# First causal attention in blocks of half the queries and four heads, TensorE's order from an estimate of engine times

**Profile.** How to read it: one execution, slowest core, us unless ns; L and a number is a source line. 1 busy time by engine, 2 the same in 40 slices (tenths; PEclk the granted TensorE clock), 3 DMA queues, 4 the chain that set the end, 5 groups by cost and what they waited for, 6 DMA issues and landing times. The chain is left out here.

```text
span 534.9 us, 7984 instructions; the slowest of 8 cores (532.1 to 534.9 us)
## 1 busy us (share of the span) xinstructions
PE 439.7 (82%) x2615; PEld 209.7 (39%) x2615; DVE 343.3 (64%) x945; ACT 305.3 (57%) x562; POOL 200.9 (38%) x242
## 2 busy tenths in 40 slices
PE   1968699999889575999999999958457898865996
PEld 0321133333223362444444444424222544433885
DVE  5499999999400248697566655554787788116664
ACT  2760089999888243446555555535614865854564
POOL 9010016586845110455555555533400110210564
PEclk9976799999999767899999999996975999996898
DMA  5442002222100007100000000000010000000000
GB/s 126 129 108 57 1 1 90 89 90 89 47 0 1 1 1 205 39 1 1 0 2 0 2 0 1 0 2 0 1 39 1 0 2 1 1 2 1 2 1 12
DMA packets 9465, 15.32 MB, mean 29 GB/s; under 512 B 2096, under 2 KB 6576, under 8 KB 9104
## 3 DMA queue, kind: packets, MB, share of 16 engines
q1 hardware_dynamic: 9424, 14.81, 10.2%
HBM read 13.06 MB, written 0.13 MB: 25 GB/s over the span
## 5 line engine op out<-in xcount | busy, mean ns | idle before, releaser
L1085 ACT ACTIVATE prob_attention<-ps 128x512 f32<-128x512 f32 (+1 forms) x224 | 115.0, 593 | 56.6 <-PE ps L1031 56.1
L1585 POOL TENSOR_TENSOR hl_moe<-hidden_moe,hh_moe 128x512 f16<-128x512 f32 (+1 forms) x99 | 98.8, 998 | 100.8 <-ACT hh_moe L1431 99.7
L1431 ACT ACTIVATE hh_moe<-hidden_moe 128x512 f16<-128x512 f32 (+1 forms) x99 | 55.4, 559 | 83.5 <-DVE hidden_moe L1551 81.8
L1551 DVE TENSOR_TENSOR hidden_moe<-ps,gated_moe 128x512 f32<-128x512 f32 (+1 forms) x96 | 57.9, 603 | 62.4 <-DVE gated_moe L1543 48.6
L1006 PE MATMUL ps<-k_stack,q_stack 128*128 128x512 f16 (+3 forms) x304 | 84.1, 358 | 15.0 <-DVE k_stack L1199 3.5
L1031 PE MATMUL ps<-q_stack,k_stack 128*128 128x256 f16 (+3 forms) x352 | 73.1, 302 | 4.0 <-ACT prob_attention L1085 3.2
L1228 POOL TENSOR_SCALAR_AFFINE_SELECT prob_attention<-prob_attention 128x512 f32<-128x512 f32 x48 | 29.5, 635 | 121.9 <-ACT prob_attention L1085 121.9
L1260 PE MATMUL ps<-xl,wh 128*128 128x512 f16 (+1 forms) x198 | 70.9, 358 | 1.9 <-PEq L226 1.7
L1261 PE MATMUL ps<-xh,wl 128*128 128x512 f16 (+1 forms) x198 | 70.8, 358 | 0.0
L1262 PE MATMUL ps<-xh,wh 128*128 128x512 f16 (+1 forms) x198 | 70.5, 356 | 0.0
L1177 DVE TENSOR_REDUCE half_max_attention<-ps 128x1 f32<-128x512 f32 x96 | 62.5, 685 | 1.3 <-PE ps L1006 0.7
(11 more groups left out here) (150 smaller groups left out, 552.8 us busy)
## 6 DMA issues: line engine op xcount, KB each, us to landing
raw_weights_attention<-in_experts SPq DMA_DIRECT2D x11, 576.0 KB, 3.7
w_pick<-in_pick SPq DMA_DIRECT2D x1, 1024.0 KB, 13.8
q_stack<-q_flat SPq DMA_DIRECT2D x16, 64.0 KB, 2.0
w_k_decay<-in_k_decay SPq DMA_DIRECT2D x1, 960.0 KB, 10.3
w_b_wu<-in_b_wu SPq DMA_DIRECT2D x1, 864.0 KB, 6.8
x_first<-in_x SPq DMA_DIRECT2D x2, 256.0 KB, 3.9
x_tok<-in_x_own_order SPq DMA_DIRECT2D x1, 512.0 KB, 15.0
w_b_wq<-in_b_wq SPq DMA_DIRECT2D x1, 512.0 KB, 4.1
```

The lines of the kernel that those rows point to most:

```text
L1085: nc.scalar.activation(prob[:, n % PROBS, h, 0:width], bank(S_BANKS + t % ST_BANKS)[:, 0:width], ACT.Exp, scale=scores.scale).then_inc(exp ...
L1431: nc.scalar.activation(hh[:, u % RING, :], hidden[:, u % RING, :], ACT.Copy).then_inc(high_done, 1)
L1551: nc.vector.tensor_tensor(hidden[:, u % RING, :], turn_bank("P", u)[:, 0:width], gated[:, u % RING, :], ALU.mult)\
L1585: nc.gpsimd.tensor_tensor(hl[:, u % RING, :], hidden[:, u % RING, :], hh[:, u % RING, :], ALU.subtract)\
```

**Starting point.**

| what | us |
|---|---|
| median of 3 runs | 548.27 |
| lowest and highest of them | 537.26, 582.67 |
| the profiled execution's own time | 536.63 |
| its span, slowest core (core 2) | 534.9 |
| spans of all 8 cores | 532.1 to 534.9 |
| busy PE (TensorE matmuls), of that span | 439.7 |
| busy DVE (VectorE) | 343.3 |
| busy ACT (ScalarE) | 305.3 |
| busy POOL (GpSimd) | 200.9 |

**Task.**

```python
def attn_a(x, Wq, bq, Wkd, bkd, Wku, bku, Wo, bo):        # x: 2 x 1024 x 128, 16 heads
    q = (x @ Wq + bq).reshape(B, T, H, D)
    kv_latent = gelu(x @ Wkd + bkd)                       # exact gelu
    kv = (kv_latent[..., :L] + kv_latent[..., L:]) @ Wku + bku
    k = kv[..., :C].reshape(B, T, H, D)
    v = kv[..., C:].reshape(B, T, H, D)
    attn = einsum('bqhd,bkhd->bhqk', q, k) / sqrt(D)
    attn = where(tril(ones((T, T))), attn, -inf)
    attn = softmax(attn, axis=-1)
    out = einsum('bhqk,bkhd->bqhd', attn, v).reshape(B, T, C)
    return out @ Wo + bo

x = x + attn_a(layernorm(x), ...)
x = x + ffn(layernorm(x), ...)
x = x + attn_b(layernorm(x), ...)
x = x + ffn(layernorm(x), ...)
```

**Modification.** The first attention gets a function of its own. A block is now one half of the queries (512) and one group of four heads, eight blocks in all: first the four groups for the first half, then the four for the second. The maxima of a block are turned and written on their own, so there are eight turns and eight times four small DMAs. Products of several narrow pieces are laid side by side in one bank. The result of a block needs one bank, and blocks take turns with two. TensorE's list comes from `mixed_order`: a loop that keeps an estimate of when TensorE, VectorE, ScalarE, GpSimd and the banks are free, and puts next the item that can start first; among those that can start within 0.1 us of it, the one whose engine would run dry soonest. The experts' weights are loaded by pairs, and ScalarE converts a batch at fixed steps, the first two batches ahead of any exponential; GpSimd splits them by pairs.

```diff
-                attention_phase(nc, phase("attention1", scope), CausalScores(w, q_stack, k_stack), w, v_group,
-                                attn_first, bank, later=(later_loaded, len(later)),
-                                aside=(ins["experts"], wh, wl, x_tok))
+                causal_attention(nc, phase("attention1", scope), w, q_stack, k_stack, v_group, attn_first, bank,
+                                 (later_loaded, 16 * (len(later) + 1)), (ins["experts"], wh, wl, x_tok))
...
+def mixed_order(todo, steps, s_banks, st_banks, probs, first_units, transfer, lead):
+    free, exps, values, whole = [], [], [], []
+    maxima, rows, sums = {}, {}, {}
+    keys_done = pe = dve = act = pool = 0.0
+    turn = turned_back = n = i = given = 0
+    blocks = 1 + max(step[0] for step in steps)
+    order = []
+    while True:
+        choices = []
+        if turn in maxima:
+            choices.append((max(pe, bank_free() + HOP, maxima[turn] + HOP), -1.0, ("MT", turn, 0, 0)))
+        if given < len(todo):
+            item, (_, _, costs, needs) = todo[given][0], todo[given]
+            start = max(pe, bank_free() + HOP, keys_done + HOP if needs else 0.0)
+            choices.append((start, dve - start - lead, item))
+        if n < len(steps) and n - probs < len(values) and steps[n][0] in rows:
+            start = max(pe, exps[-st_banks] + HOP if len(exps) >= st_banks else 0.0, rows[steps[n][0]])
+            choices.append((start, act - start, ("ST", n, i, 0)))
+        v = len(values)
+        if v < n and steps[v][0] - 2 < turned_back:
+            b = steps[v][0]
+            start = max(pe, whole[v] + HOP, sums[b - 2] + HOP if b - 2 in sums else 0.0)
+            choices.append((start, (probs - (n - v)) * sum(a for _, a in steps[v][1]), ("PV", v, 0, 0)))
+        if turned_back in sums:
+            choices.append((max(pe, bank_free() + HOP, sums[turned_back] + HOP), 0.4, ("ON", turned_back, 0, 0)))
+        if not choices:
+            return order
+        first = min(start for start, _, _ in choices)
+        start, _, item = min((c for c in choices if c[0] <= first + 0.1), key=lambda c: c[1])
+        order.append(item)
+        kind, a = item[0], item[1]
+        if kind in ("S", "K"):
+            _, last, (on_pe, on_act, on_dve), _ = todo[given]
+            given += 1
+            pe = start + on_pe
+            if kind == "K":
+                act = max(act, pe + HOP) + on_act
+                dve = keys_done = max(dve, act + HOP) + on_dve
+            else:
+                dve = max(dve, pe + HOP) + on_dve
+            free.append(dve)
+            if last:
+                dve += 0.3
+                maxima[a] = dve
...
+        elif kind == "ST":
+            _, banks, _, selections, after = steps[n]
+            pe = start + banks[i][0]
+            act = max(act, pe + HOP, values[n - probs] + HOP if n >= probs else 0.0) + banks[i][1]
+            exps.append(act)
+            i += 1
+            if i == len(banks):
+                if selections:
+                    pool = max(pool, act + HOP) + 0.64 * selections
+                whole.append(pool if selections else act)
+                act += after
...
+class CausalBlocks:
...
-    def units(self):
-        half = KT // 2
+    def blocks(self):
+        return [(half, g) for half in range(2) for g in range(NG)]
+    def columns(self, half):
+        return slice(half * BANK, (half + 1) * BANK)
+    def max_row(self, b):
+        half, g = self.blocks()[b]
+        return [self.q_stack[PITCH1 * h + ROWS1:PITCH1 * h + ROWS1 + 1, g, h, self.columns(half)] for h in range(HG)]
+    def units(self, half):
         units = []
         for h in range(HG):
-            for i in range(half):
-                n = (i + 1) * P
-                ends = [(i, 0, 0), (i + half, BANK, 1)]
-                for some in ([ends] if 2 * n <= BANK else [ends[:1], ends[1:]]):
-                    pieces = [(h, tile, k0, k0 + n, x * n) for x, (tile, k0, _) in enumerate(some)]
-                    places = [2 * tile + part for tile, _, part in some]
-                    units.append((pieces, (h, places, n, ("causal", ALU.add, BANK - n))))
-            for i in range(half, KT):
-                units.append(([(h, i, 0, BANK, 0)], (h, [2 * i], BANK, None)))
+            if half:
+                units += [[(h, i, 0, BANK, 0, False)] for i in range(self.HALF)]
+            for some in ([3], [0, 2]):
+                col, pieces = 0, []
+                for i in some:
+                    n = (i + 1) * P
+                    pieces.append((h, i, half * BANK, n, col, True))
+                    col += n
+                units.append(pieces)
+            if h % 2:
+                units.append([(h - 1, 1, half * BANK, 2 * P, 0, True), (h, 1, half * BANK, 2 * P, 2 * P, True)])
...
+    def steps(self, half):
+        h4 = range(HG)
+        first = half * self.HALF
+        before = [[[(h, j, 0, BANK, 0)] for h in h4] for j in range(first + 1)]
+        return before + [[[(h, first + 1, P, BANK, 0), (h, first + 3, 3 * P, BANK, 3 * P)] for h in h4],
+                         [[(h + x, first + 2, 2 * P, BANK, 2 * P * x) for x in range(2)] for h in h4[::2]]]
...
+    S_BANKS, ST_BANKS, O_BANK = 3, 3, 6
+    PROBS = 4
...
+    CONVERTED_AFTER = (None, None, 1, 3, 8, 11, 15, 18, 22, 25, 28)
+    BATCHES = len(CONVERTED_AFTER)
...
+    for b, (half, g) in enumerate(blocks):
+        units = plan.units(half)
+        for u, pieces in enumerate(units):
+            on_dve = sum(0.08 + 1.04e-3 * width for _, _, _, width, _, _ in pieces)
+            todo.append((("S", b, u, 0), u == len(units) - 1,
+                         (columns(sum(width for _, _, _, width, _, _ in pieces)), 0.0, on_dve), False))
+    timed = []
+    for n, (b, s, some) in enumerate(steps):
+        width = sum(q1 - q0 for _, _, q0, q1, _ in some[0])
+        of_head = width * len(some) // HG
+        timed.append((b, [(columns(width), 0.05 + 0.84e-3 * width)] * len(some), 4 * columns(of_head), len(diagonal(n)),
+                      2.4 if n in CONVERTED_AFTER else 0.0))
+    order = mixed_order(todo, timed, S_BANKS, ST_BANKS, PROBS, len(plan.units(0)), 4.2, 0.0)
+    slots = [item for item in order if item[0] in ("S", "MT", "ON")]
+    number = {item: n for n, item in enumerate(slots)}
...
+            def load(k, i):
+                if k >= 2:
+                    sp.wait_ge(raw_low, BATCH * (k - 2) + i + 1)
+                part, pair = slice(i * 3 * P, (i + 1) * 3 * P), k * BATCH + i
+                sp.dma_start(raw[:, k % 2, part], experts[:, pair * 3 * P:(pair + 1) * 3 * P]).then_inc(raw_loaded[k % 2], 16)
+            for pair in range(2 * BATCH):
+                load(*divmod(pair, BATCH))
+            for kind, a, u, _ in order:
+                if kind == "MT":
+                    sp.wait_ge(slot_free, number["MT", a, 0, 0] + 1)
+                    for h, row in enumerate(plan.max_row(a)):
+                        sp.dma_start(row, max_neg[h * HALF:(h + 1) * HALF, a, :]).then_inc(max_loaded[a], 16)
+                if kind == "MT" and a == 0 or kind == "ST" and a and u == len(steps[a][2]) - 1:
+                    for k, i in split_after(a - 1):
+                        if k + 2 < BATCHES:
+                            load(k + 2, i)
...
+            def convert(k):
+                act.wait_ge(raw_loaded[k % 2], 16 * BATCH * (k // 2 + 1))
+                nc.scalar.activation(raw[:, k % 2, :], raw[:, k % 2, :], ACT.Copy, scale=WS).then_inc(raw_times, 1)
+                act.wait_ge(raw_times, k + 1)
+                nc.scalar.activation(high_of(k), raw[:, k % 2, :], ACT.Copy).then_inc(raw_high, 1)
+            for k in range(BATCHES):
+                if CONVERTED_AFTER[k] is None:
+                    convert(k)
+            for kind, n, i, _ in order:
+                if kind == "ST":
+                    _, _, some = steps[n]
+                    width = sum(q1 - q0 for _, _, q0, q1, _ in some[i])
+                    t = exps_before[n] + i
+                    if n >= PROBS and i == 0:
+                        act.wait_ge(pv_done, n - PROBS + 1)
+                    act.wait_ge(st_full, t + 1)
+                    nc.scalar.activation(prob[:, n % PROBS, i, 0:width], bank(S_BANKS + t % ST_BANKS)[:, 0:width],
+                                         ACT.Exp, scale=scale).then_inc(exp_done, 1)
+                    if i == len(some) - 1:
+                        for k in range(BATCHES):
+                            if CONVERTED_AFTER[k] == n:
+                                convert(k)
+                elif kind == "PV" and n in last_step:
+                    copy_out(steps[n][0])
```

More of the change, by code:

```diff
@@ L733, in take @@
                                          bias=self.w["factors"][:, CK2:CK2 + 1])
[L736 to L742, removed]
-        self.q_stack, self.k_stack = q_stack, k_stack
[L745 to L755, removed]
-    def units(self):
-        half = KT // 2
+HOP = 0.2
```

(85 more changed lines are left out.)

247 lines of the change are left out of this document (added).

**Estimate beforehand.** VectorE was taken to set the first attention's end, with the early start paying off ScalarE's backlog. The stage ends 14.8 us sooner, less 2 us for stalls: from 537.3 us to 525 us, range 518 to 538.

**Effect.** New time over old: 0.9831, so faster.

The changed kernel took 527.9 us (median of 4 runs: 527.4, 527.8, 528.0 and 538.9). The kernel before took 536.3 and 537.3 us in the two runs beside it that enter the ratio, and 536.5 us in the median of 19 more, made beside the last two experiments. The ratio of the two, from runs side by side, is 0.9831 with a 95% interval of 0.9802 to 0.9859: faster by 1.7%, about 9 us. Single runs at 538.9 us (after) and at 548.3 and 582.7 us (before) are in a second, slower state of the chip, and don't enter the ratio.

The account below looks back on a forecast made before the run.

Parts of the forecast that it names:

- Direction and size: Whole kernel: 525 us from 537.3; faster by over 2% given 0.56, within 2% 0.37, slower 0.07.
- The first exponential near 51 us: Start of first attention: first block's maxima after about 7 us, at 44.5, then 6.1 us; ScalarE starts near 51, not 67.9.
- From the last maxima to the last exponential's end: End of first attention: 6.1 us to the row's arrival, 26 exponentials taking 15.6 us, last one over at 164 against 176.8.
- the tail behind it: After the last exponential: 8.6 us before; one copy and one turn back in place of two save some 2.
- The last maxima near 142.5 us: First attention: VectorE sets the end; four more turns of maxima add about 2 us, so last maxima near 142.5.
- the stage's end: First attention ends near 170.6 us, 14.8 us less than before.
- 2 us taken off for stalls in a list fixed from estimates: First attention: 2 us of the gain deducted for stalls in an order fixed from estimated costs.
- The rival, all seven later turns stopping ScalarE for 6.1 us: First attention: each later turn stops ScalarE 6.1 us, its end 195 against 177, kernel about 553 us; slower given 0.07.

Follow-up runs that it names:

- the last two experiments: Estimated list on the old blocks of the kernel before: 537.6 us; changed kernel's half-size blocks with evenly spread products and better spread numbers: 537.7 us.

**Why the prediction was right, and where it was off.**

The main cause of the gain is that two things came together, and neither made the kernel faster by itself in the forms that were tried. Half-size blocks let ScalarE begin its exponentials at 51.3 us in place of 67.9 and leave it 34 in place of 55 of them behind the last maxima (the last block's own are 26 in place of 36); the list made from estimated times keeps all three engines fed while TensorE is nearly full. Both together: 527.9 us. The blocks with evenly spread products: 542.4 us, and 537.7 with the best numbers found for the spread. The estimated list on the old blocks: 537.6 us. The kernel before: 536.5 us. In the stage alone the blocks are worth something without the list: with the best spread the attention ended at 182.7 us in place of 185.4, and with the estimated list at 176.5.

One part of the change was not separated. Together with the new blocks, four conversions of the experts' weights (4.7 us of ScalarE) moved ahead of the first exponential, and none is left behind the last maxima, where two had been. The run with the estimated list on the old blocks left them where they were, so what they give by themselves, or to the old blocks, is not shown.

- *Direction and size.* Foreseen was 525 us and a gain of 12.3 us; measured were 527.9 and about 9. Right in direction, and somewhat too large: "faster by over 2%" had been given the best chance, 0.56, and the measured 1.7% is within 2%, which had 0.37.
- *The first exponential near 51 us.* It came at 51.3. The first block's maxima took 9.2 us (37.4 to 46.6) and not 7, but from them to the first exponential it was 4.7 and not 6.1. That the early start pays off ScalarE's backlog was right: with the first exponential held back to 67.9 us, on the same blocks and with the list made anew for it, the kernel took 533.3 us, 5.4 more.
- *From the last maxima to the last exponential's end, 6.1 us until the last block's exponentials begin, and 15.6 us for its 26.* Measured were 5.5 and 16.3 us, 21.7 in sum as foreseen, and the tail behind it 6.4 against 6.6. The two small errors cancel. ScalarE was busy for most of the 5.5 us, as it still had 8 exponentials of the block before.
- *The last maxima near 142.5 us.* This step failed: they came at 148.3, and these 5.8 us are the whole miss of the stage's end (170.6 foreseen, 176.5 measured). The prediction took VectorE as what sets the end and gave it 2 us more work; its work grew by 2.9, but its idle time by 5.0. The term left out is TensorE, which in the kernel before was as full as VectorE, 71.0 and 70.6 of 76 us between 65 and 141. By starting the exponentials early the change moves TensorE's work for them and for the values ahead of the last maxima too: 110 exponentials lie ahead of them in place of 89, and TensorE has 103.8 us of busy time in place of 92.2 up to that point, 39.6 of 40 us between 104 and 144. With three quarters of the values' product left out for all tiles of keys but the first, the last maxima came at 142.6 us, though 1 us or so of that is a shorter fall of the clock on that core. Some 1.4 to 1.9 us of the 5.8 is TensorE's clock: with products added only to keep it at work at 84 to 96 us, they came at 146.4. What the rest of the 5 us of idle time would be with a better list was not tried.
- *2 us taken off for stalls in a list fixed from estimates.* Too little as a size, and put in the wrong place: the list is what the gain hangs on. The same blocks with a list of fixed costs lost up to 14.6 us, and the prediction had no term and no rival for that.
- *The rival, all seven later turns stopping ScalarE for 6.1 us.* It did not come about: from the later maxima to their block's first exponential it was 4.3 to 6.3 us, but ScalarE waited only 23 us in front of exponentials in all, small gaps included, and not seven times 6.1. The long stop was one of 10.2 us, at 86.7 to 96.8 us, where the first large block's products take VectorE 20 us while ScalarE has only a small block to do, and TensorE's queue waited 0.2 us for a row of maxima. It is real, though, where the list ignores the row's time: with evenly spread products TensorE stood 8.4 us for it, 4.5 at once.

In the kernel with evenly spread products a product ST, with keys on the partitions, stood at the head of TensorE's list and waited 4.5 us for its row of maxima, and the products S behind it, with queries on the partitions, waited the same 4.5 us with free banks. The Trainium skill's "PSUM — Partial Sum Buffer" says in its section "Engine vs sequencer instructions" that matmuls start and complete in program order; the trace agrees.

**What to carry to other kernels.**

When three engines share a stage, cutting the blocks smaller lets the last engine in the chain start early, but it also packs more of TensorE's work ahead of the point that sets the end; add up every such engine's work up to that point too, not only the one that looks full. An in-order queue must not have at its head a product that waits for a DMA while others are ready: list as much ready work as the round trip takes (here about 4 us, several score products) between the maxima and their first use. Judge block shape and instruction order together, since each alone left the kernel's time where it was or made it longer here.

**What the runs showed of the hardware.**

TensorE's granted clock fell in the middle of the stage, and work that nobody needs paid for itself. From 88 to 92 us it had 2.15 us of products in 4 (one per VectorE reduction), then it stood at half speed from 92.5 to 99.3 us on the slowest core, just when the large block's exponentials began; on cores 4 and 6 it stood there for 3.4 us only. With one more 512-column product behind each it had 3.19 of 4 us, the clock stayed at 1.00, and the kernel took 526.2 us in place of 527.9. In the kernel before, the granted clock was 0.62 in the stretch with score products alone (34 to 65 us); it can have cost little there, as VectorE was busy for 29.3 of the 31 us.

The two speeds can be read from score products of 512 columns, all of one form. The timeline of the changed kernel, TensorE's rows, from 94 to 100 us:

```profile
96.10 1.49 PE L1034 MATMUL ps<-q_stack,k_stack 128*128 128x512 f16 x3
...
98.23 1.06 PE L1034 MATMUL ps<-q_stack,k_stack 128*128 128x512 f16 x2
99.09 0.48 PE L1009 MATMUL ps<-k_stack,q_stack 128*128 128x512 f16 x1
99.41 0.38 PE L1034 MATMUL ps<-q_stack,k_stack 128*128 128x512 f16 x1
99.62 0.38 PE L1009 MATMUL ps<-k_stack,q_stack 128*128 128x512 f16 x1
99.84 0.38 PE L1034 MATMUL ps<-q_stack,k_stack 128*128 128x512 f16 x1
```

At full clock (granted 1.00 from 99.3 us) one starts every (99.84 - 99.41) / 2 = 0.215 us; at half clock (0.50 from 93 to 99 us) three show as 1.49 us and two as 1.06, so they start 0.43 us apart. The Trainium skill, "TensorE: Matmul & The Clock Gate", in its section "Wait — 56ns, not 53.3ns?", has 426.7 ns from start to start at 1.2 GHz and 215.7 ns at 2.4 GHz for 512 columns. These rows agree within their rounding.
